# Three kept sets of attention probabilities, one set of turned products, and new order tables

## The diff under test

`p`, `z`, `rz` and `woz` get room for three head pairs in place of two, and the index of the set is the running number of the head pair modulo 3. `m` holds one pair of sequences instead of two, and the turn waits for the final products of the pair before. The two temporary arrays of the Fourier stage lie in `e1t` and `e2t` instead of in `m`. Table `A` is unchanged; tables `P`, `F` and `L` have new slots.

```diff
--- before.py
+++ after.py
@@ -41,6 +41,9 @@
 RING = 3
 
 
+KEPT = 3
+
+
 WARM0, WARM, WARM_FIN, WARM_T = 12, 12, 8, 20
 
 FOUR_AT, FOUR_SINE, FOUR_WEIGH = (2, 8, 14, 20, 26, 32, 38, 44, 50), 56, 56
@@ -48,58 +51,58 @@
 A = {'Q': 11, 'RZ': 7, 'PV': (12, 15), 'MT': 15, 'G': 11}
 
 
-P = {'H1': 4,
- 'H1_ACT': 3,
+P = {'H1': 5,
+ 'H1_ACT': 4,
  'TOK': (8, 10),
  'TOK_DVE': 9,
  'LNA': 11,
  'SQA': 11,
- 'LNA2': 12,
- 'LNB': 16,
- 'SQB': 17,
- 'LNB2': 21,
- 'T': 28,
- 'T_ACT': (29, 29),
- 'V': 33,
- 'V_ACT': (33, 34)}
-
-
-F = {'FIN': (10, 12, 13, 14),
+ 'LNA2': 13,
+ 'LNB': 21,
+ 'SQB': 25,
+ 'LNB2': 27,
+ 'T': 31,
+ 'T_ACT': (31, 31),
+ 'V': 35,
+ 'V_ACT': (34, 36)}
+
+
+F = {'FIN': (10, 10, 12, 14),
  'LN': 14,
  'SQ': 15,
- 'LN2': 19,
+ 'LN2': 17,
  'T': 23,
- 'T_ACT': 22,
+ 'T_ACT': 21,
  'R': 25,
- 'R_ACT': 29,
+ 'R_ACT': 28,
  'L': 33,
  'GATE': (34, 35, 37, 45, 45, 51, 57),
  'GATE_ACT': (33, 47),
- 'E1': (36, 43, 51),
+ 'E1': (36, 44, 49),
  'E1_ACT': (36, 45, 49),
- 'E2': (41, 47, 52),
+ 'E2': (41, 47, 53),
  'E2_DVE': (41, 47, 53),
- 'Y': (57, 60, 61, 63),
+ 'Y': (57, 61, 63, 63),
  'Y_DVE': (57, 61, 63, 63)}
 
 
-L = {'FIN': (11, 13, 20, 24),
- 'LN': 12,
- 'SQ': 0,
- 'LN2': 17,
- 'T': 28,
- 'T_ACT': 9,
- 'R': 34,
- 'R_ACT': 24,
- 'L': 45,
- 'GATE': (18, 18, 22, 29, 30, 32, 59),
- 'GATE_ACT': (50, 52),
- 'E1': (33, 33, 46),
- 'E1_ACT': (11, 30, 48),
- 'E2': (38, 53, 56),
- 'E2_DVE': (17, 21, 26),
- 'Y': (56, 58, 61, 61),
- 'Y_DVE': (61, 63, 63, 63)}
+L = {'FIN': (15, 17, 30, 31),
+ 'LN': 8,
+ 'SQ': 3,
+ 'LN2': 11,
+ 'T': 31,
+ 'T_ACT': 6,
+ 'R': 39,
+ 'R_ACT': 21,
+ 'L': 50,
+ 'GATE': (16, 16, 28, 41, 42, 43, 60),
+ 'GATE_ACT': (58, 63),
+ 'E1': (33, 36, 49),
+ 'E1_ACT': (10, 39, 57),
+ 'E2': (49, 51, 58),
+ 'E2_DVE': (13, 23, 24),
+ 'Y': (60, 63, 63, 63),
+ 'Y_DVE': (60, 60, 60, 63)}
 
 
 
@@ -194,16 +197,13 @@
         kf = sb("kf", [128, 2, 2, S])
         v = sb("v", [128, 2, 2, 4, C])
         g = sb("g", [128, 2, 2, S])
-        p = sb("p", [128, 16, S])
+        p = sb("p", [128, 8 * KEPT, S])
         nmax = sb("nmax", [128, 16])
-        z = sb("z", [128, 2, 8])
-        rz = sb("rz", [128, 2, 8])
-        woz = sb("woz", [128, 2, 8, C])
-        m = sb("m", [128, 2, 2, 2 * HEADS, 4, 32])
-
-        flat = m[:, :, :, :, :, :].rearrange("q a b n j o -> q (a b n j o)")
-        turns, ids_sb = (flat[:, n * GCOL:(n + 1) * GCOL] for n in (2, 3))
-        ids_sb = ids_sb.bitcast(I32)
+        z = sb("z", [128, KEPT, 8])
+        rz = sb("rz", [128, KEPT, 8])
+        woz = sb("woz", [128, KEPT, 8, C])
+        m = sb("m", [128, 2, 2 * HEADS, 4, 32])
+
         flat_feat = feat[:, :, :].rearrange("q p t -> q (p t)")
         four_cols = (slice(0, QT), slice(QT, 2 * QT), slice(2 * QT, GCOL))
         hatt = sb("hatt", [128, 8, C])
@@ -215,6 +215,10 @@
         gs = sb("gs", [128, 10, 8])
         e1t = sb("e1t", [128, EP, TOK])
         e2t = sb("e2t", [128, NE, S])
+
+
+        turns = e1t[:, :, :].rearrange("q e t -> q (e t)")[:, 0:GCOL]
+        ids_sb = e2t[:, :, :].rearrange("q e t -> q (e t)")[:, 0:GCOL].bitcast(I32)
         y = sb("y", [128, 2, 2, NE, C])
         ys = sb("ys", [128, 2, 2, 4, C])
         o = sb("o", [128, 8, C])
@@ -404,16 +408,17 @@
 
             def pv(i, a, hh):
 
+                kept = (HH * i + a) % KEPT
                 if hh == 0:
                     wait(pe, mtd, HH * i + a)
                     pe.wait_ge(wozd, 2 * (HH * i + a) + 2)
                 for oh in range(2):
                     n = 2 * hh + oh
                     for mm in range(4):
-                        keys = p[:, 8 * (a % 2) + 2 * mm + hh, :].rearrange("q (j r o) -> q r j o", j=4, r=4)
+                        keys = p[:, 8 * kept + 2 * mm + hh, :].rearrange("q (j r o) -> q r j o", j=4, r=4)
                         for r in range(4):
                             last = pe.matmul(m_bank[quarter(r), 128 * n:128 * n + 128],
-                                             woz[:, a % 2, 2 * mm + hh, 32 * oh:32 * oh + 32], keys[:, r, :, :],
+                                             woz[:, kept, 2 * mm + hh, 32 * oh:32 * oh + 32], keys[:, r, :, :],
                                              start=(mm == 0), stop=(mm == 3), skip_group_check=True)
                 last.then_inc(pvd, 1)
 
@@ -480,7 +485,7 @@
                         for b2 in range(2):
                             for q in range(2):
                                 last = pe.matmul(f_bank[quarter(2 * b2 + q), :], v[:, par, b2, jj, quarter(q)],
-                                                 m[:, par, b2, :, jj, :], start=(jj == 0), stop=(jj == 3))
+                                                 m[:, b2, :, jj, :], start=(jj == 0), stop=(jj == 3))
                         if jj == 3:
                             last.then_inc(fin_ps, 1)
                 if slot == f["T"]:
@@ -613,10 +618,11 @@
                 a, r = c // 8, c % 2
                 act.wait_ge(maxed, SLOTS * i + c + 1)
 
-                wait(act, pvd, 2 * (HH * i + a - 2) + c % 2 + 1)
-                nc.scalar.activation(p[:, c % 16, :], bank("S", i, c - r)[:, 512 * r:512 * r + 512], ACT.Exp,
+                wait(act, pvd, 2 * (HH * i + a - KEPT) + c % 2 + 1)
+                kept = (HH * i + a) % KEPT
+                nc.scalar.activation(p[:, 8 * kept + c % 8, :], bank("S", i, c - r)[:, 512 * r:512 * r + 512], ACT.Exp,
                                      bias=nmax[:, c % 16:c % 16 + 1],
-                                     accum_out=z[:, a % 2, c % 8:c % 8 + 1]).then_inc(expd, 1)
+                                     accum_out=z[:, kept, c % 8:c % 8 + 1]).then_inc(expd, 1)
 
             def queries_out(i, quad):
                 act.wait_ge(gps, QUADS * i + quad + 1)
@@ -722,12 +728,14 @@
 
             def recip_sums(i, a):
                 dve.wait_ge(expd, SLOTS * i + 8 * a + 8)
-                nc.vector.reciprocal(rz[:, a % 2, :], z[:, a % 2, :]).then_inc(rzd, 1)
-
-            def turn(i, par, a):
+                kept = (HH * i + a) % KEPT
+                nc.vector.reciprocal(rz[:, kept, :], z[:, kept, :]).then_inc(rzd, 1)
+
+            def turn(i, a):
                 dve.wait_ge(pvd, 2 * (HH * i + a) + 2)
+                wait(dve, fin_ps, i)
                 b2, n = a // 4, 4 * (a % 4)
-                nc.vector.transpose(m[:, par, b2, n:n + 4, :, :].rearrange("q n j o -> q (n j o)"),
+                nc.vector.transpose(m[:, b2, n:n + 4, :, :].rearrange("q n j o -> q (n j o)"),
                                     m_bank[:, :]).then_inc(mtd, 1)
 
             def mean(n, i, x):
@@ -917,7 +925,7 @@
                         reduced(dve, nc.vector, 2, FOUR_AT.index(slot))
                     found = at(slot, A["MT"], i)
                     if found and (slot >= A["MT"] or prev):
-                        turn(found[0], par if slot >= A["MT"] else 1 - par, found[1])
+                        turn(*found)
                     found = at(slot, A["RZ"], i)
                     if found and (slot >= A["RZ"] or prev):
                         recip_sums(*found)
@@ -949,7 +957,7 @@
                     recip_sums(*found)
                 found = at(slot, A["MT"], PAIRS)
                 if slot < A["MT"] and found:
-                    turn(found[0], 1, found[1])
+                    turn(*found)
                 ffn(PAIRS - 1, 1, slot, L)
 
 
@@ -958,12 +966,13 @@
             def over_sums(i, a):
 
                 pool.wait_ge(rzd, HH * i + a + 1)
+                kept = (HH * i + a) % KEPT
                 for n in range(2):
                     four = slice(4 * n, 4 * n + 4)
                     nc.gpsimd.tensor_tensor(
-                        woz[:, a % 2, four, :].rearrange("q (m h) c -> q m h c", h=2),
+                        woz[:, kept, four, :].rearrange("q (m h) c -> q m h c", h=2),
                         k("wo").rearrange("q (m c) -> q m c", m=4)[:, 2 * n:2 * n + 2, :].unsqueeze(2).to_broadcast([128, 2, 2, C]),
-                        rz[:, a % 2, four].rearrange("q (m h) -> q m h", h=2).unsqueeze(3).to_broadcast([128, 2, 2, C]),
+                        rz[:, kept, four].rearrange("q (m h) -> q m h", h=2).unsqueeze(3).to_broadcast([128, 2, 2, C]),
                         ALU.mult).then_inc(wozd, 1)
 
             def wide(x):
```

## The program it belongs to

```python
f = fourier(ids)                            # 24 features + bias
h = layernorm(relu(f @ W1 + b1) @ W2 + b2) * gamma + beta + 0.1 * (f @ Wres + bres)
x = layernorm(h)
# attention: 8 query heads of 64, one shared key and value head, 512 tokens a sequence
q = x @ Wq.T;  k = x @ Wk.T;  v = x @ Wv.T          # in the reference's own reshapes
attn = softmax(q k / sqrt(8))
h = h + (attn v) @ Wo.T
x = layernorm(h)
# mixture of 6 experts, the two best by router, three layers each
h = h + sum_top2(weight_e * expert_e(x))
```

## Baseline

| what | value |
|---|---|
| median of 3 runs | 801.54 us (798.57 to 805.35) |
| the profiled execution's own time | 804.77 us |
| its span | 802.9 us |
| TensorE matmul busy | 702.3 us (87%) |
| VectorE busy | 568.3 us (71%) |
| ScalarE busy | 476.1 us (59%) |
| GpSimd busy | 299.2 us (37%) |
| mean granted TensorE clock | 0.97 of full speed |

### Profiler output for the unedited kernel

One profiled execution on the slowest core, in us unless ns is written; L12 is line 12 of the kernel. 1 busy time (PEld: TensorE's weight loads), 2 busy tenths in 40 slices (PEclk: granted clock), 3 DMA queues, 4 the chain that ended last, 5 costly groups with the idle time before them and its releaser, 6 DMA issues.

```text
span 802.9 us, 31729 instructions
## 1 busy us (share of the span) xinstructions
PE 702.3 (87%) x14160; PEld 390.1 (49%) x14160; DVE 568.3 (71%) x1079; ACT 476.1 (59%) x1200; POOL 299.2 (37%) x366
## 2 busy tenths in 40 slices
PE   5688879898998999898998999898998999999871
PEld 4445436454554446444554446444554445554631
DVE  6477755867867786867767786867768687677537
ACT  2456575686557765586467765576566756676220
POOL 1143111621665127521565117531566118310804
PEclk8799999999999999999999999999999999999996
DMA  4000000000000000000000000000000000000000
GB/s 155 1 2 2 2 2 2 3 3 2 4 16 3 3 2 17 2 2 2 4 17 2 3 2 16 3 2 3 3 16 3 2 3 11 8 3 2 2 15 14
DMA packets 9448, 7.22 MB, mean 9 GB/s; under 512 B 8672, under 2 KB 8800, under 8 KB 9184
## 3 DMA queue, kind: packets, MB, share of 16 engines
q1 hardware_dynamic: 9312, 5.20, 2.1%
HBM read 3.10 MB, written 2.10 MB: 6 GB/s over the span
## 4 chain that ended last, share of the span: by engine, by line
PE 64%; DVE 22%; ACT 6%; issue 4%; POOL 3%; DMA 0%; SPq 0%; DVEq 0%; ACTq 0%; POOLq 0%
PE m_bank L415 25%; PE s_bank L389 21%; DVE nmax L720 8%; ACT p L617 4%; PE f_bank L482 4%; DVE e2t L889 3%; PE s_bank L401 2%; PE s_bank L528 2%; DVE st L735 2%; POOL st L982 1%; PE s_bank L544 1%; PE s_bank L517 1%; DVE st L743 1%; PE s_bank L452 1%; PE f_bank L498 1%
## 5 line engine op out<-in xcount | busy, mean ns | idle before, releaser
L617 ACT ACTIVATE p<-s_bank,nmax 128x512 f32<-128x512 f32 x512 | 347.5, 687 | 237.3 <-DVE nmax L720 236.6
L720 DVE TENSOR_REDUCE nmax<-s_bank 128x1 f32<-128x512 f32 x512 | 327.3, 682 | 111.7 <-PE s_bank L389 110.9
L389 PE MATMUL s_bank<-kf,g 64*64 64x512 f32 x2048 | 267.1, 607 | 37.4 <-ACT p L617 29.5
L415 PEld LDWEIGHTS m_bank<-p,woz 128*32 128x32 f32 x8192 | 222.5, 112 | 113.5 <-issue 113.0
L415 PE MATMUL m_bank<-p,woz 128*32 128x128 f32 x8192 | 256.4, 278 | 10.8 <-POOL woz L963 10.8
L963 POOL TENSOR_TENSOR woz<-cst,rz 128x256 f32<-128x256 f32 x128 | 81.0, 654 | 339.0 <-DVE rz L725 339.0
L389 PEld LDWEIGHTS s_bank<-kf,g 64*64 64x64 f32 x2048 | 63.8, 133 | 146.1 <-ACT p L617 84.2
L617 ACT ACTIVATION_READ_ACCUMULATOR p<-s_bank,nmax 128x1 f32 x512 | 102.9, 201 | 0.0
L730 DVE STREAM_TRANSPOSE m<-m_bank 128x512 f32<-128x512 f32 x64 | 45.7, 713 | 32.0 <-PE m_bank L415 31.1
L982 POOL TENSOR_TENSOR st<-st,power 128x8 f32<-128x8 f32 x24 | 39.9, 1664 | 56.8 <-DVE st L745 56.3
L266 POOL TENSOR_TENSOR y<-y,gt 128x768 f32<-128x768 f32 x30 | 44.3, 1476 | 36.0 <-DVE y L903 36.0
(11 more groups left out here) (110 smaller groups left out, 498.0 us busy)
## 6 DMA issues: line engine op xcount, KB each, us to landing
tower_out<-o SPq DMA_DIRECT2D x16, 128.0 KB, 2.4
cst<-consts SPq DMA_DIRECT2D x1, 1166.0 KB, 8.7
m<-ids SPq DMA_DIRECT2D x1, 896.0 KB, 6.0
cst<-consts SPq DMA_DIRECT2D x1, 544.0 KB, 4.3
cst<-consts SPq DMA_DIRECT2D x1, 288.0 KB, 6.3
m<-ids SPq DMA_DIRECT2D x1, 128.0 KB, 2.4
cst<-consts SPq DMA_DIRECT2D x1, 3.5 KB, 2.2
```

The lines of the kernel that those rows point to most:

```text
L389: last = pe.matmul(double[half(q), 512 * r:512 * r + 512], g[half(r), a // 2 % 2, a % 2, first:first + 64], kf[half(r), par, a // 4, :], s ...
L415: last = pe.matmul(m_bank[quarter(r), 128 * n:128 * n + 128], woz[:, a % 2, 2 * mm + hh, 32 * oh:32 * oh + 32], keys[:, r, :, :], start=(m ...
L617: nc.scalar.activation(p[:, c % 16, :], bank("S", i, c - r)[:, 512 * r:512 * r + 512], ACT.Exp, bias=nmax[:, c % 16:c % 16 + 1], accum_out ...
L720: nc.vector.tensor_reduce(nmax[:, c % 16:c % 16 + 1], bank("S", i, c - r)[:, 512 * r:512 * r + 512], AX.X, ALU.max, negate=True).then_inc( ...
```

## Measured

New time over old: 0.966, so faster.

The changed kernel takes 773.78 us (median of 4 runs, 772.43 to 774.89) against 800.48 us before (4 runs on the same chip): a ratio of 0.966, 95% interval 0.961 to 0.970, so 3.4% faster. The profiled execution's span falls from 802.9 to 772.1 us.

What follows compares the result with a forecast made beforehand. TensorE was taken to bound the steady part, with only its idle time to win. From 801.5 us, minus 8 for the moved second norm, plus 3.5 for added ScalarE waiting, came 797 us, range 784 to 809.

Steps and rivals of the forecast that it cites:

- The third set of probabilities and the single set of turned products: Storage of probabilities and turned products: no wait of ScalarE or the turn is won; both parts cost and bring 0 us.
- TensorE idles about 6.9 us a pair: Steady part, 310 to 400 us: TensorE busy 83.15 of 90 us; only the idle rest, close to 45 us over seven pairs, winnable.
- Moving the next pair's second norm out of the crowd: Crowded stretch 331.37 to 342.17 us: norm from slots 16 and 21 to 21 and 27 wins 1.2 of 2.8 us, seven times, 8 us.
- The first of the seven pairs gains the same 1.2 us: First pair: the 1.2 us gain from the moved second norm was counted seven times, 8 us in all.
- the first and last stages keep nearly their order: First and last stages of the kernel: order nearly kept, no time given for them.
- The first norm's second half at 13 instead of 12 and the experts' norm at 17 instead of 19: Those two moves, with the first norm's square staying at 15: 0.5 us more ScalarE waiting per pair, 3.5 us lost.
- The feared chain: GpSimd's later first-norm chain holds ScalarE's square and VectorE's sum 2 us more per pair, about 815 us; slower by over 1%: 0.20.
- The rest of table F: Experts' steps of the pair before: only the experts' norm's move from 19 to 17 was priced, the other moves not.

## Review

### Why the prediction was wrong

It gave 797 us with a range of 784 to 809; measured were 773.78. The kernel went faster by 26.7 us where 4.5 were forecast.

**The main cause of the outcome is the new order of the steps, by two tables, P and F.** With the three tables alone, and the old storage, the kernel took 773.33 us against 802.34. With P alone it took 789.71, with F alone 783.82. A pair of sequences is counted from its first row maximum to that of the next; a steady one went from 90.89 to 87.20 us.

- *The third set of probabilities and the single set of turned products cost and bring nothing.* Right. The steady pair takes 87.20 us with and without them, and ScalarE's exponentials never wait for the products in either trace.
- *TensorE idles about 6.9 us a pair, and only that can be won.* Right in the main for the steady pairs: 6.85 us became 3.60, just under half of what there was, and 0.44 us of the 3.69 are busy time. Not right for the first pair, where 4.1 of 6.7 us won are busy time, at a granted clock of 0.94 instead of 0.91.
- *Moving the next pair's second norm out of the crowd gives 1.2 us a pair.* Right in place and size for the steady pairs: with that norm moved alone they took 89.68 us, 1.21 less, and so they did with all of table P. That the size is met so closely is partly luck. It was an estimate of how much of 2.8 us would go, and the move turned waits of 1.06 us for the experts' tokens and 0.23 us for ScalarE's copy of them into one of 1.52 us for the copy. Of the first norm only the last operations stood in that crowd: VectorE's sums for it were done at 326.1 us, ahead of the stretch.
- *The first of the seven pairs gains the same 1.2 us, and the first and last stages keep nearly their order.* **This step failed for the first pair.** It runs the same preparation of its successor, in the same slots, without any experts. In the two traces it lost 6.7 us, more than any other pair: 2.6 of idle time, the rest by the clock. Four kernels with the old table P took 90.06 to 92.10 us for it and four with the new one 83.95 to 86.00. With the old one its slots 16 to 39 held two stretches of 3.4 us at half of the clock in each trace, with the new one none in three traces and one in the fourth. Ahead of the first maximum nothing changed (35.54 and 35.43 us), as forecast.
- *The first norm's second half at 13 instead of 12 and the experts' norm at 17 instead of 19 cost 0.5 us a pair.* **This step failed in its sign.** The experts' norm moved alone made a steady pair 0.89 us shorter, and the steady pairs are equally long, 89.68 us, with the first norm's second half at 12 and at 13. The feared chain did not form: after the change ScalarE's square follows the exponential of slot 15 without a wait, and VectorE's sum behind it does not wait either. What moved was GpSimd's scaling of the tokens, earlier. Before, a small VectorE operation started 0.01 us behind it and took 1.06 us instead of 0.17, and the maximum, the exponential and the copy that TensorE waited for stood behind that operation; 1.06 - 0.17 is the 0.89 us. TensorE's wait of 1.06 us at the transposes for the same tokens went too, but the chain of what ended last doesn't go through it.
- *The rest of table F had no term.* **This was the largest omission in the steady pairs.** The last products Y at slots 61 and 63 instead of 60 and 61 give 0.74 us a pair alone; slots 40 to 47 lose 0.79 us with table F, where one of the first expert products moves from slot 43 to 44, which was not run alone. With the experts' norm (0.89) they make 2.42 of the 2.59 us that F alone gives. The last pair lost 1.3 us, 1.1 of them with Y moved alone (77.83 to 76.69 us).

So the forecast priced one move out of at least four that TensorE's gaps hung on, and gave one of the others the wrong sign. 1.2 us a pair was right for its move; 3.69 us was the sum.

### What to carry to other kernels

When a change resets order tables, list every gap of the bounding engine in one period, each with its releaser, and look in the diff for a move at each gap, not only at the widest crowd; a gap of 1 us at the period's end is paid as often as one in the middle. Follow the chain behind each gap as well: the engine that a gap is put down to need not be the one whose delay sets the time. In this kernel a block of another stage's work did best on an in-order engine behind several of its urgent operations in a row, not between two of them, and a ring place did best whose reader doesn't stand last in a queue. Price the first period on its own: here it had 17.4 us of idle time where a steady one had 6.85, and the new order took both idle time and stretches at the lower clock out of it.

### What the runs showed of the hardware

**A 128x8 operation on VectorE took 1.06 us instead of 0.17.** It started 0.01 us behind a 128x512 operation on GpSimd and ended 0.03 us behind it; with the two apart it took 0.17 us, while VectorE's reductions kept their length of 0.67 to 0.69 us beside GpSimd's work. The Trainium skill, page "SBUF — State Buffer", section "Who interferes with whom", states that VectorE and GpSimd share one pair of ports as an exclusive lock, that forms such as tensor_scalar can take it, and that the one that comes second is held until the first is done, while reductions never contend. The trace agrees in both, 1.06 against 0.17 us and 0.67 to 0.69 us unchanged. In a table of slots this makes GpSimd's starting times a part of VectorE's load: 67.38 us a pair before, 66.49 with the experts' norm moved two slots earlier and no work removed.

**The first pair's length changes by microseconds between kernels with the same order in it.** With the old table P it took 92.10, 90.69, 90.72 and 90.06 us in four kernels, at busy times of 74.71, 73.33, 73.34 and 72.53 us for nearly the same idle time (17.4 to 17.5) and a granted clock of 0.91 or 0.92; pairs 2 to 5 of the kernel before, at a clock of 1.00, all take 90.88 or 90.89 us. So a change of less than 1 us a pair is read from the steady pairs, and the kernel's time follows only within about 2 us.
